# Attention scores from split bfloat16 parts: the stack filled by twelve SBUF copies instead of a DRAM round trip

**Profile.** The page is one execution under the profiler, slowest core; times in us unless marked ns, Lnnn a source line. Parts: engine busy times, 40 slices in busy tenths (PEclk is TensorE's granted clock), DMA queues, the critical chain, the costliest instruction groups (busy, mean ns, idle before and its releaser), DMA issues.

```text
span 178.2 us, 3769 instructions
## 1 busy us (share of the span) xinstructions
PE 149.3 (84%) x1245; PEld 92.9 (52%) x1246; DVE 129.0 (72%) x320; ACT 115.8 (65%) x281; POOL 111.6 (63%) x154
## 2 busy tenths in 40 slices
PE   5839726398888959999999999999999999998770
PEld 1515411196546546665766666666665656655220
DVE  2886868135887976887969797886989889895201
ACT  3135990007886728797977979797867757678640
POOL 7929992068794978979678696965743404134033
PEclk9996995559999969999999999999999999999998
DMA  2842599993768390678595958769496674010100
GB/s 61 226 169 62 150 267 206 232 251 97 177 178 179 73 213 14 120 181 181 136 185 156 233 107 199 142 159 199 117 221 156 117 149 91 4 31 4 33 29 29
DMA packets 28709, 24.64 MB, mean 138 GB/s; under 512 B 3530, under 2 KB 25298, under 8 KB 28690
## 3 DMA queue, kind: packets, MB, share of 16 engines
q1 hardware_dynamic: 28048, 24.39, 59.6%
q10 hardware_dynamic: 610, 0.01, 0.2%
q0 software_dynamic: 32, 0.00, 0.0%
HBM read 15.87 MB, written 8.39 MB: 136 GB/s over the span
## 4 chain that ended last, share of the span: by engine, by line
POOL 34%; issue 30%; DMA 12%; DVE 7%; PE 6%; SPq 5%; ACT 4%; POOLq 1%; ACTq 0%; DVEq 0%
POOL z L316 6%; POOL result L344 6%; POOL summed L353 6%; POOL normed L336 5%; POOL rest L327 5%; DMA parts_dram<-parts 4%; DMA stack<-parts_dram 3%; DMA ids_col<-in_L_ffn_ids_dram 3%; POOL parts L329 3%; DVE nmax L649 2%; PE out_ps L776 2%; SPq L235 2%; PE qk_ps L851 2%; SPq L194 2%; DVE bn L558 2%
## 5 line engine op out<-in xcount | busy, mean ns | idle before, releaser
L649 DVE TENSOR_REDUCE nmax<-max_ps 128x2 f32<-128x512 f32 x128 | 82.2, 674 | 20.3 <-PE max_ps L789 20.0
L454 ACT ACTIVATE probs<-exp_ps 128x512 f32<-128x512 f32 x128 | 72.8, 593 | 24.4 <-PE exp_ps L805 23.7
L789 PE MATMUL max_ps<-stack 96*128 96x256 bf16 x256 | 51.2, 283 | 14.0 <-DMA stack<-parts_dram 7.3
L805 PE MATMUL exp_ps<-stack 98*128 98x256 bf16 x256 | 48.9, 274 | 1.9 <-ACT probs L454 1.7
L789 PEld LDWEIGHTS max_ps<-stack 96*128 96x128 bf16 x256 | 19.4, 98 | 40.5 <-DVE nmax L649 13.9
L336 POOL TENSOR_TENSOR normed<-att,rden 128x256 f32<-128x256 f32 x16 | 9.9, 620 | 44.2 <-DVE rden L684 44.2
L820 PE MATMUL out_ps<-probs,values 128*32 128x256 f32 x512 | 34.3, 385 | 0.7 <-ACT probs L454 0.7
L805 PEld LDWEIGHTS exp_ps<-stack 98*128 98x128 bf16 x256 | 24.1, 98 | 9.2 <-ACT probs L454 5.5
L316 POOL TENSOR_SCALAR z<-x_flat,mean_var,rstd 128x128 f32<-128x128 f32 x28 | 22.8, 820 | 9.2 <-DVE rstd L580 9.1
L677 DVE STREAM_TRANSPOSE att<-out_ps 128x512 f32<-128x512 f32 x16 | 11.5, 717 | 16.1 <-PE out_ps L820 16.1
L820 PEld LDWEIGHTS out_ps<-probs,values 128*32 128x32 f32 x512 | 13.4, 109 | 13.0 <-issue 3.8
(11 more groups left out here) (93 smaller groups left out, 145.2 us busy)
## 6 DMA issues: line engine op xcount, KB each, us to landing
parts_dram<-parts SPq DMA_DIRECT2D x16, 384.0 KB, 4.9
stack<-parts_dram SPq DMA_DIRECT2D x15, 384.0 KB, 4.6
stack<-parts_dram SPq DMA_DIRECT2D x15, 256.0 KB, 5.2
stack<-parts_dram SPq DMA_DIRECT2D x17, 128.0 KB, 5.5
out_dram<-result SPq DMA_DIRECT2D x16, 128.0 KB, 4.9
x_flat<-in_L_attn_x_dram SPq DMA_DIRECT2D x1, 768.0 KB, 7.8
x_flat<-in_L_attn_x_dram SPq DMA_DIRECT2D x1, 640.0 KB, 8.0
x_flat<-in_L_attn_x_dram SPq DMA_DIRECT2D x2, 256.0 KB, 3.2
```

What stands on the lines that cost most here:

```text
L454: nc.scalar.activation(probs[:, u, :, :], exp_ps[u % 2][:, :, :], ACT.Exp, scale=SCALE)\
L649: nc.vector.tensor_reduce(nmax[:, n % 2, u * TT:(u + 1) * TT], max_ps[u % 2][:, :, :], AX.X, ALU.max, negate=True).then_inc(max_done, 1)
L789: last = nc.tensor.matmul(max_ps[u % 2][:, t, :], stack[0:STACK, s, 0, u, t * P:(t + 1) * P], stack[0:STACK, s, 1, u, :], start=True, stop ...
L805: last = nc.tensor.matmul(exp_ps[u % 2][:, t, :], stack[:, s, 1, u, t * P:(t + 1) * P], stack[:, s, 0, u, :], start=True, stop=True)
```

**Old kernel.**

| what | value |
|---|---|
| median of 3 executions | 177.47 us (177.01 to 179.58) |
| the profiled execution, its own time | 180.02 us |
| span of its trace | 178.2 us |
| granted TensorE clock, mean | 0.938 |
| busy: TensorE matmuls, VectorE, ScalarE, GpSimd | 149.3, 129.0, 115.8, 111.6 us |
| DMA queue of SyncE: packets, MB, share of 16 engines | 28048, 24.39 MB, 59.6% |
| write of the parts, 384 KB, issue to landing (median) | 4.9 us |
| reads into the stack, 384, 256 and 128 KB | 4.6, 5.2, 5.5 us |
| row of maxima, high and low, 4 KB each | 2.1 and 1.7 us |

**Reference program.**

```python
q = (xn @ Wq + bq).reshape(B, S, H, dk).transpose(0, 2, 1, 3)
k = (xn @ Wk + bk).reshape(B, S, H, dk).transpose(0, 2, 1, 3)
v = (xn @ Wv + bv).reshape(B, S, H, D).transpose(0, 2, 1, 3)
scores = jnp.einsum('bhsd,bhtd->bhst', q, k) / jnp.sqrt(dk)
p = jax.nn.softmax(scores, axis=-1)
att = jnp.einsum('bhst,bhtd->bhsd', p, v)
out = att.reshape(S, B, D, H).sum(axis=-1).reshape(B, S, D)
...
x = x + attention(layernorm(x)) + adapters(layernorm(x))
```

**Patch.** The scratch in DRAM is gone. Each of a batch's six parts is copied straight from `parts` to the places of the stack that hold it: part 2 to three groups, 1 to two, 0 to one, and the same for the keys. That is twelve DMAs of 64 KB per batch, in 512-byte pieces, instead of one write of 384 KB and three reads of 384, 256 and 128 KB. The six coarse copies wait for ScalarE's coarse parts, the others for the split's second and third steps. ScalarE's overwriting of `parts` now waits for the copies of batch n-4 to land. Batch 0's two half-head loads are gone too: its first score waits for all twelve copies. The copies of batch i+4 come last in a turn of SyncE's loop, behind the store.

```diff
+    PAIRS = [(0, 3), (1, 4), (2, 5), (1, 3), (2, 4), (2, 3)]
+    COPIES = 2 * len(PAIRS)
...
-            def write_parts(n):
...
-                split_done(sp, n, 3)
-                sp.dma_start(scratch[n % SCRATCHES].rearrange("r (p s) -> p r s", p=P), parts[:, n % PARTS, :, :])\
-                  .then_inc(parts_stored[n % PARTS], 16)
-
-            def read_stack(n):
...
-                release(sp, exp_scores, (n - STACKS + 1) * H)
-                sp.wait_ge(parts_stored[n % PARTS], 16 * (n // PARTS + 1))
-
-
-                for heads in ((range(0, HALF), range(HALF, H)) if n == 0 else (range(0, H),)):
-                    row, lo, hi = 0, heads.start, heads.stop
-                    for count in (3, 2, 1):
-                        sp.dma_start(
...
+            def copy_part(n, part):
+
+                side = 0 if part < 3 else 1
+                for group, pair in enumerate(PAIRS):
+                    if pair[side] == part:
+                        sp.dma_start(stack[DK * group:DK * (group + 1), n % STACKS, side, :, :].rearrange("k h s -> k (h s)"),
+                                     parts[:, n % PARTS, part, :]).then_inc(stack_loaded[n % STACKS], 16)
+
+            def copy_coarse(n):
+                if n < B:
+                    release(sp, exp_scores, (n - STACKS + 1) * H)
+                    for side in range(2):
+                        sp.wait_ge(qk_in_sbuf, 2 * n + side + 1)
+                        copy_part(n, 2 + side)
+
+            def copy_fine(n):
+                if n < B:
+                    for step, both in ((2, (1, 4)), (3, (0, 5))):
+                        split_done(sp, n, step)
+                        for part in both:
+                            copy_part(n, part)
...
             load_adapters(sp, 0, 6)
-            write_parts(0)
+            copy_coarse(0)
+            copy_fine(0)
             load_adapters(sp, 6, K)
-            read_stack(0)
-            write_parts(1)
-            write_parts(2)
-            read_stack(1)
+            copy_coarse(1)
+            copy_fine(1)
+            copy_coarse(2)
             load_tokens(4, 20, 32)
-            write_parts(3)
-            read_stack(2)
-            write_parts(4)
+            copy_fine(2)
+            copy_coarse(3)
+            copy_fine(3)
             write_rows(0)
-            read_stack(3)
-            write_parts(5)
             for i in range(0, B + 1):
                 write_rows(i + 1)
-                read_stack(i + STACKS - 1)
                 store(i - 1)
-                write_parts(i + LEAD_PROJ)
+                copy_coarse(i + STACKS - 1)
+                copy_fine(i + STACKS - 1)
...
-                        split_done(act, n - PARTS, 1)
-                        release(act, parts_stored[n % PARTS], 16 * (n // PARTS))
+                        copied(act, n - PARTS)
...
-                    if n == 0 and u == 0:
-                        pe.wait_ge(first_half, 16 * LOADS)
-                    if u == (HALF if n == 0 else 0):
-                        pe.wait_ge(stack_loaded[s], 16 * LOADS * (n // STACKS + 1))
+                    if u == 0:
+                        copied(pe, n)
```

More of the change, by code:

```diff
@@ L18 @@
 LEAD_SCORES = 14
-STACKS, SCRATCHES, TOKENS, VALUES, PARTS = 5, 8, 9, 6, 4
+STACKS, TOKENS, VALUES, PARTS = 5, 9, 6, 4
 EARLY_Z, EARLY_SPLIT, EARLY_QK = 2, 2, 4
@@ L41, in build @@
     assert D == P and A == 32 and G * C == D and HALF * A == P
-    scratch = nc.dram_tensor("parts_dram", (SCRATCHES, 6, P * S), BF16, kind="Internal").ap()
+    PAIRS = [(0, 3), (1, 4), (2, 5), (1, 3), (2, 4), (2, 3)]
+    COPIES = 2 * len(PAIRS)
     x_tiles = x.rearrange("b (t p) d -> p (b t) d", p=P)
@@ L129, in build @@
         x_loaded = [sem(f"x_loaded{i}") for i in range(5)]
-        first_half = sem("first_half")
         ids_loaded, qk_loaded, wv_loaded = sem("ids_loaded"), sem("qk_loaded"), sem("wv_loaded")
@@ L149, in build @@
         split_early, split_late = sem("split_early"), sem("split_late")
-        parts_stored = [sem(f"parts_stored{i}") for i in range(PARTS)]
         stack_loaded = [sem(f"stack_loaded{i}") for i in range(STACKS)]
@@ L180, in split_done, with copied @@
                 engine.wait_ge(split_late, 3 * (n - EARLY_SPLIT) + step)
+        def copied(engine, n):
+            if n >= 0:
+                engine.wait_ge(stack_loaded[n % STACKS], 16 * COPIES * (n // STACKS + 1))
         def rows_done(engine, n):
@@ L188, in build @@
         STATS = [(0, TT), (TT, 5 * TT), (5 * TT, 10 * TT), (10 * TT, NT)]
-        LOADS = 3
         def load_adapters(engine, lo, hi):
@@ L224, in read_stack @@
-            def read_stack(n):
-                if n >= B:
-                    return
-                s = n % STACKS
-                release(sp, exp_scores, (n - STACKS + 1) * H)
-                sp.wait_ge(parts_stored[n % PARTS], 16 * (n // PARTS + 1))
-                for heads in ((range(0, HALF), range(HALF, H)) if n == 0 else (range(0, H),)):
-                    row, lo, hi = 0, heads.start, heads.stop
-                    for count in (3, 2, 1):
-                        sp.dma_start(
[L236 to L240, removed]
+            def copy_part(n, part):
[4 more added lines that the diff above has]
+                                     parts[:, n % PARTS, part, :]).then_inc(stack_loaded[n % STACKS], 16)
```

**Estimate beforehand.** The prediction took TensorE's matmuls to bound the steady part at 7.95 us per batch. It summed 0 to -1 us at the start and 0 to +1.5 in sixteen batches to 178.0 us, no change beyond 2%, range 174.5 to 184.5.

**Effect.** New time over old: 1.197, so slower.

The changed kernel took 213.5 us (median of 4, 211.89 to 214.76) and the kernel before 178.45 us (median of 4, 177.01 to 179.58). The ratio is 1.197, with a 95% interval of 1.189 to 1.205: slower by 35 us, far outside the range of the forecast.

What follows compares the result with a forecast made beforehand.

Steps and rivals of the forecast that it cites:

- In the steady part the kernel is bound by TensorE's matmuls: Steady part: matmuls busy 20.00 of 20 us, a batch takes 7.95 us; the change takes nothing off the path.
- The turn of SyncE's queue: Steady part: twelve copies at 0.43 to 0.49 us bring a turn to 7.2 to 7.9 us of 7.95, just fitting.
- Rows of maxima and store, 2.0 us of that turn: SyncE's queue, steady part: rows of maxima take 1.6 us with the wait between them, the store 0.42.
- The way to the other side, 182 us: Steady part: issues stall, turn 8.3 us, rows late by 0.35 us in some 12 batches, 4.2 us; slower by over 2%: 0.34.
- Twelve issues for batch 0 end at 23.6 and land near 26: Start: batch 0's issues run from 18 us to 23.6, and their copies land near 26.
- about 1 us earlier: Start: batch 1's twelve issues end near 31 and land near 33, about 1 us earlier; its first score came at 34.2.
- The 6.12 us that it had batch 1's first score wait: Start, before the change: batch 1's first score waits 6.12 us, to 34.2, for reads of the stack.
- 18 more copies, 8.5 us: Start: 18 more copies and a token load precede the first rows of maxima, which leave near 42.5, as before.
- The DMA share "should stay near" 0.77: Steady part: share stays near 0.77, since a third of the bytes goes and the small pieces double.

**Why the prediction was wrong.**

The main cause is shown: SyncE's queue takes 0.66 us to issue each of the twelve copies of a batch (0.64 where no issue stalls), so a turn of its loop takes 10.10 us where TensorE needs 7.95, and the rows of maxima, which the same queue issues, come late in nearly every batch. With half as many copies of the same bytes a turn was 7.95 us again and the kernel took 187.51 us; with as many copies of half the bytes a turn was 10.09 us and it took 214.46. The kernel before took 179.68 us beside them.

- **"In the steady part the kernel is bound by TensorE's matmuls", and there the change can only add**: right for the kernel before (busy 40.00 of 40 us), and again so with six copies. After the change it no longer is: 35.82 of 40.
- **The turn of SyncE's queue, "7.2 to 7.9 us of the 7.95 there are: it just fits"**: this is the step that failed. Its term for the copies was 0.43 to 0.49 us each, 5.2 to 5.9 together, taken from the reads out of DRAM. Twelve loads of 64 KB out of DRAM do cost that, 5.61 us, and the kernel with them took 188.31 us. Twelve copies from SBUF to SBUF took 7.64 to 8.64 in the steady turns. The sum was therefore at least 7.64 - 5.9 = 1.7 us short per turn, and since it had left next to no room, that was loss: the period grew by 10.10 - 7.95 = 2.15 us, of which 1.7 is the turn without stalls (9.65) and 0.45 mostly stalled issues.
- **Rows of maxima and store, 2.0 us of that turn**: 102.44 - 100.49 = 1.95 were measured, but the agreement is luck. The forecast had a wait between the two rows, which is gone when the queue comes late (1.6 us became 1.27), and the store took 0.58 us and a gap where 0.42 was forecast.
- **A better row stood in the trace of before**: the rows of maxima go from SBUF to SBUF too, and took 0.51 us to issue after a rest, 0.56 to 0.59 right behind one another, with 4 KB each. The prediction used them for their own cost and priced the copies by another kind of transfer. At 0.59 with a gap of 0.05, twelve are 7.7 us and the turn is 9.7. Timeline of SyncE before (start us, us issuing):

```profile
43.17 0.56 SPq L249 DMA_DIRECT2D stack<-nmax_low  x1
49.51 0.51 SPq L246 DMA_DIRECT2D stack<-nmax_high  x1
50.06 0.59 SPq L249 DMA_DIRECT2D stack<-nmax_low  x1
```

- **The way to the other side, 182 us, from a turn of 8.3 us with issues that "stall behind full rings"**: its path was right, the queue overruns and the rows of maxima come late. Its size and its reason were not: 0.35 us per batch where it was 2.15, most of it the plain price of an issue and 0.45 mostly stalls. What a stalled issue waits behind, no run shows.
- **"Twelve issues for batch 0 end at 23.6 and land near 26", the first score of batch 1 "about 1 us earlier"**: batch 0's first score came at 26.23, as forecast, but because the issues began at 16.73 and not at 18; they took 7.74 us, not 5.6, and one error hid the other. The 6.12 us that it had batch 1's first score wait before the change were the transfer's; TensorE stood still for 4.35 of them. Now that score came at 36.42 instead of 34.24, so 2.2 us later. Its twelve issues, from 26.74, took 7.9 us with a short wait in them.
- **"18 more copies, 8.5 us" ahead of the first rows of maxima**: a miscount. Behind batch 1's twelve stand 6 coarse and 6 fine of batch 2 and 12 of batch 3, which is 24. Its own 18 would have put the rows near 40.0; 24 at 0.47 give 42.8, near the 42.5 it named. At the real price, with 48 copies in 32.34 us from the start, it was 52.06. That is 9.6 us of the loss.
- **The DMA share "should stay near" 0.77, as "a third of the bytes goes, the small pieces double"**: it fell to 0.33. The third holds for the parts alone; of all the queue moves it is a quarter. Twice as many 512-byte pieces did not fill the engines, and halving them again, to a share of 0.18, changed nothing.

What stays open: the 8 us by which the kernel with six copies is still slower than the one before. Between the two profiled executions (185.40 and 180.02 us) the rows of maxima are 3.5 us late from the second on (53.05 against 49.51), after the late landings of its start, and 1.3 us more from one turn of 8.71 us instead of 7.38. No run took the token load or the order of the start apart. Why an issue costs more from SBUF to SBUF is open too.

**What to carry to other kernels.**

Before splitting a transfer, add up a turn of the queue that issues it: the number of issues times the price of that kind of issue, taken from a row with the same source and destination memories, and compare it with the period. A queue that also carries a small urgent transfer passes every overrun on to whoever waits for that transfer, although the small one itself lands as fast as ever (here 1.7 us). A total of the bytes saved says nothing about such a queue. Here merging twelve copies into six took 26 us off and halving the bytes none; but the merged copies were still 8 us behind the round trip through DRAM, which needs four issues per batch.

**What the runs showed of the hardware.**

- The price of an issue goes by the kind of transfer and hardly by its size. SBUF to SBUF: 0.598 us at the median with 64 KB, 0.599 with 128 KB in pieces twice as long, 0.613 where most had 32 KB; with 4 KB 0.57 to 0.60 right behind another of the kind and 0.50 to 0.55 after a rest. DRAM to SBUF: 0.42 with 64 KB. The Trainium skill (Perfetto Trace Analysis, section What "DMA-bound" means) says that large descriptors are what matters where the sequencer is the limit too; here pieces of twice the length left the issue at 0.599 us, and fewer issues brought the time down, so for this kernel the measurement decides for their number.
- The issue right behind one from SBUF to SBUF is dearer as well, when it is itself of one of the other two kinds. The store of the result, SBUF to DRAM, took 0.58 us at the median behind a row of maxima, and 0.42 where reads out of DRAM stood between them. The first of the loads out of DRAM behind a row took 0.52, the others 0.42.
- Single issues stall now and then, of each of these kinds: twelve loads out of DRAM took 5.61 or 6.64 us, twelve copies 7.64 to 8.64, one row of maxima 1.51, one store 1.71.
- Six copies of 128 KB per batch kept the DMA engines busy for 0.71 of the same 40 us, and twelve of 64 KB for 0.33, landing after 4.6 and 2.3 us at the median. The bytes per batch are the same, and the rates were 117 and 90 GB/s, as the first has the shorter period. The share counts the time that packets took, and so is no measure of load across shapes: the kernel before moved 167 GB/s at 0.76. Company lengthens a transfer: 64 KB copies issued right behind the 768 KB token load landed after up to 5.8 us instead of 2.3. How much of the 0.71 is company and how much the length of the pieces was not tried.
